# A three-layer hybrid kernel on one core: the expert blocks load their last operand group in the next section, and four pieces of side work are split

### Which function is being tuned?

```python
q = (x @ qw + qb).reshape(B, S, N_HEADS, HEAD_DIM).transpose(0, 2, 1, 3)
k = (x @ kw + kb).reshape(B, S, N_KV, HEAD_DIM).transpose(0, 2, 1, 3)
v = (x @ vw + vb).reshape(B, S, N_KV, HEAD_DIM).transpose(0, 2, 1, 3)
scores = jnp.einsum('bhqd,bhkd->bhqk', q, k) / np.sqrt(HEAD_DIM).astype(np.float32)
attn = jax.nn.softmax(scores, axis=-1)
out = jnp.einsum('bhqk,bhkd->bhqd', attn, v)
return out @ ow + ob
...
h = jax.nn.gelu(jnp.einsum('ecd,edf->ecf', padded_x, w1), approximate=False)
out_padded = jnp.einsum('ecf,efd->ecd', h, w2)
```

### What was edited?

There are two parts. First, the operands of the last group (18 transfers) are no longer loaded at the end of a section but by SyncE at the opening of the next one; the wait for them stands ahead of the first maxima that read them. The setup section loads three groups and no longer four. Second, the pieces mix, q, kv and v are cut into two halves on TensorE: before, the piece stood between the maxima and the first part of the values; now the first half follows the first part of the values, and the second half follows the second score pair. The wait for bank 7 moves with the first half; the signal that a piece is done follows the second half. A q or kv projection is cut by columns (256 and 256 of 512), mix and v by tiles. The engines that read the pieces are unchanged.

```diff
--- before.py
+++ after.py
@@ -898,11 +898,18 @@
                 done, value = read_by(piece)
                 pe.wait_ge(F[done] if isinstance(done, str) else done, value)
 
-        def piece_tensor(pe, piece, tail, more, spare=False):
+        SPLIT = ("mix", "q", "kv", "v")
+
+        def piece_tensor(pe, piece, tail, more, spare=False, half=None):
             kind, c = piece
             bank = bank_of(piece, spare)
             s = slice(c * HALF, (c + 1) * HALF)
-            tiles = range(4 * c, 4 * c + 4)
+            tiles, cols, eighth = range(4 * c, 4 * c + 4), slice(0, HALF), range(NT)
+            if half is not None:
+                tiles = tiles[2 * half:2 * half + 2]
+                cols = slice(half * HALF // 2, (half + 1) * HALF // 2)
+                s = slice(c * HALF + cols.start, c * HALF + cols.stop)
+                eighth = range(4 * half, 4 * half + 4)
 
             def part(j):
                 return PS[:, bank, (j % 4) * P:(j % 4 + 1) * P]
@@ -920,7 +927,8 @@
                 pe.wait_ge(F["aT"], 2)
                 for j in tiles:
                     ins = pe.matmul(part(j), aT[:, j, :], f_ow[:, :], start=True, stop=True)
-                ins.then_inc(F["op"], 1)
+                if half != 0:
+                    ins.then_inc(F["op"], 1)
             elif kind == "source":
                 for j in tiles:
                     pe.wait_ge(F["nrm"], j + 1)
@@ -939,16 +947,21 @@
                 ins.then_inc(ln_t, 1)
             elif kind == "q":
                 pe.wait_ge(ln_zT, 2)
-                pe.matmul(PS[:, bank, :], f_qw[:, :], zT[:, s], start=True, stop=True).then_inc(F["q"], 1)
+                ins = pe.matmul(PS[:, bank, cols], f_qw[:, :], zT[:, s], start=True, stop=True)
+                if half != 0:
+                    ins.then_inc(F["q"], 1)
             elif kind == "kv":
                 pe.wait_ge(F["qf"], 2)
-                pe.matmul(PS[0:2 * KV, bank, :], f_kvw[:, :], zT[:, s], start=True, stop=True).then_inc(F["kv"], 1)
+                ins = pe.matmul(PS[0:2 * KV, bank, cols], f_kvw[:, :], zT[:, s], start=True, stop=True)
+                if half != 0:
+                    ins.then_inc(F["kv"], 1)
             elif kind == "v":
                 pe.wait_ge(F["kvf"], 2)
-                for j in range(NT):
+                for j in eighth:
                     ins = pe.transpose(PS[:, bank, j * 2 * KV:(j + 1) * 2 * KV], kvf[:, j * P:(j + 1) * P],
                                        ident[0:2 * KV, 0:2 * KV])
-                ins.then_inc(F["vt"], 1)
+                if half != 0:
+                    ins.then_inc(F["vt"], 1)
             elif kind == "count":
 
                 pe.wait_ge(F["sel"], 6)
@@ -1195,7 +1208,7 @@
                     sp.dma_start(k_op[rows, u, :], src_).then_inc(ld[u], 16)
 
         def operands_loaded(sp):
-            for u in range(F_KV):
+            for u in range(F_KV - 1):
                 sp.wait_ge(ld[u], 16 * SLOT_LOADS)
 
 
@@ -1309,6 +1322,8 @@
                         shift_tensor(pe, k)
                         turned.append(("shift", k))
                     elif n != "tokens":
+                        if (k, n) == (F_KV - 2, 0):
+                            pe.wait_ge(ld[F_KV - 1], 16 * SLOT_LOADS)
                         if (k, n) == (F_KV - 1, 0):
                             pe.wait_ge(ld[0], 16 * SLOT_LOADS)
                         maxima_tensor(pe, (k + 1) % F_KV, k, n)
@@ -1319,14 +1334,22 @@
                     pe.wait_ge(F["shl"], 16 * SHIFT_LOADS * u)
                 scores(g, 0)
                 maxima(2 * g)
-                if g < len(beside) and beside[g]:
-                    if beside[g][0] in BANKED:
+                piece = beside[g] if g < len(beside) else None
+                split = piece and piece[0] in SPLIT
+                if piece and not split:
+                    if piece[0] in BANKED:
                         bank_read(pe, turned)
-                    piece_tensor(pe, beside[g], tail, more)
-                    turned.append(beside[g])
+                    piece_tensor(pe, piece, tail, more)
+                    turned.append(piece)
                 if g:
                     values(g - 1, 0)
+                if split:
+                    bank_read(pe, turned)
+                    piece_tensor(pe, piece, tail, more, half=0)
                 scores(g, 1)
+                if split:
+                    piece_tensor(pe, piece, tail, more, half=1)
+                    turned.append(piece)
                 maxima(2 * g + 1)
                 if g:
                     values(g - 1, 1)
@@ -1357,16 +1380,20 @@
                 sp.wait_ge(F["sc"], REP * STEPS * (u + 1))
                 operands_sync(sp, u)
 
+            operands_sync(sp, F_KV - 1)
             shift_sync(sp, 1, 0)
             if not more:
                 shift_sync(sp, 2, 1)
                 shift_sync(sp, 3, 2)
+                sp.wait_ge(ld[F_KV - 1], 16 * SLOT_LOADS)
                 return
             if not tail:
+                sp.wait_ge(ld[F_KV - 1], 16 * SLOT_LOADS)
                 parts_sync(sp)
                 operands(0)
             shift_sync(sp, 2, 1)
             if tail:
+                sp.wait_ge(ld[F_KV - 1], 16 * SLOT_LOADS)
                 parts_sync(sp)
                 operands(0)
             else:
@@ -1376,8 +1403,8 @@
                 operands(1)
             operands(2)
             shift_sync(sp, 0, 3)
-            operands(3)
             operands_loaded(sp)
+            sp.wait_ge(ld[F_KV - 1], 16 * SLOT_LOADS)
             sp.wait_ge(F["shl"], 16 * SHIFT_LOADS * F_KV)
 
         def attention_scalar(act, tail, more):
```

### What does the profiler show before the change?

One profiled execution on the slowest core, in us unless ns is written; L12 is line 12 of the kernel. 1 busy time (PEld: TensorE's weight loads), 2 busy tenths in 40 slices (PEclk: granted clock), 3 DMA queues, 4 the chain that ended last, 5 costly groups with the idle time before them and its releaser, 6 DMA issues.

```text
span 3891.0 us, 67165 instructions
## 1 busy us (share of the span) xinstructions
PE 3253.6 (84%) x23946; PEld 1866.0 (48%) x23946; DVE 2830.4 (73%) x8223; ACT 1915.5 (49%) x3607; POOL 976.7 (25%) x938
## 2 busy tenths in 40 slices
PE   4777776388898898987998989999479898898987
PEld 4666766122225234255676767767222225234255
DVE  4877878688885877724787878787688894876823
ACT  2333332078783765842333333333168684775852
POOL 3544544110110201000554545455110110200000
PEclk7777776599999999998999999999689999999998
DMA  2010110200010000000000000000200000010000
GB/s 63 1 33 1 33 33 1 64 18 20 2 33 5 14 24 1 2 1 34 1 1 2 1 1 1 1 1 1 64 18 19 3 30 8 5 33 1 2 1 22
DMA packets 65613, 58.04 MB, mean 15 GB/s; under 512 B 15040, under 2 KB 49152, under 8 KB 65280
## 3 DMA queue, kind: packets, MB, share of 16 engines
q1 hardware_dynamic: 65280, 53.78, 5.1%
HBM read 41.03 MB, written 12.19 MB: 14 GB/s over the span
## 4 chain that ended last, share of the span: by engine, by line
PE 59%; DVE 23%; issue 6%; ACT 6%; POOL 2%; SPq 2%; DMA 1%; PEldq 0%; DVEq 0%; another core or an unknown queue 0%; ACTq 0%; PEld 0%; POOLq 0%
DVE mpart L1231 11%; PE ps L1298 8%; PE ps L1701 6%; PE ps L1415 6%; PE ps L1673 6%; PE ps L1426 6%; PE ps L1286 5%; PE ps L1216 5%; PE ps L1687 3%; DVE work L689 3%; PE ps L1588 3%; ACT probs L1400 2%; DVE best L686 2%; PE ps L587 2%; PE ps L563 2%
## 5 line engine op out<-in xcount | busy, mean ns | idle before, releaser
L1231 DVE TENSOR_REDUCE mpart<-ps 128x1 f32<-128x512 f32 x2048 | 1256.7, 681 | 187.6 <-PE ps L1216 175.3
L1400 ACT ACTIVATE probs<-ps 128x512 f32<-128x512 f32 x2048 | 1112.5, 597 | 437.5 <-PE ps L1286 392.5
L1298 PE MATMUL ps<-probs,v_aug 128*32 128x256 f32 x8192 | 665.5, 398 | 20.9 <-ACT attT L1392 11.5
L1216 PE MATMUL ps<-k_op,q_op 62*128 62x512 bf16 x2048 | 423.4, 410 | 168.4 <-DVE mpart L1231 131.1
L1286 PE MATMUL ps<-q_op,k_op 64*128 64x512 bf16 x2048 | 409.8, 397 | 86.6 <-SPq L150 40.4
L1726 ACT ACTIVATE c_p<-ps,c_shift 128x128 f32<-128x128 f32 (+7 forms) x256 | 189.8, 742 | 562.9 <-DVE c_shift L1762 562.8
L1464 DVE SCALAR_TENSOR_TENSOR src<-ps,wt,src 128x128 f32<-128x128 f32 x512 | 144.2, 345 | 419.7 <-PE ps L1426 419.7
L1817 POOL TENSOR_TENSOR c_p<-c_p,c_rec 128x128 f32<-128x128 f32 (+7 forms) x256 | 293.7, 1148 | 236.5 <-DVE c_rec L1769 235.7
L1286 PEld LDWEIGHTS ps<-q_op,k_op 64*128 64x128 bf16 x2048 | 99.0, 93 | 529.5 <-ACT probs L1400 400.8
L1298 PEld LDWEIGHTS ps<-probs,v_aug 128*32 128x32 f32 x8192 | 164.3, 108 | 311.9 <-issue 224.7
L1701 PEld LDWEIGHTS ps<-c_pT,c_v 128*128 128x128 f32 x2304 | 286.3, 192 | 55.5 <-issue 55.5
(11 more groups left out here) (250 smaller groups left out, 4692.8 us busy)
## 6 DMA issues: line engine op xcount, KB each, us to landing
q_op<-q_dram SPq DMA_DIRECT2D x384, 32.0 KB
v_win<-v_dram SPq DMA_DIRECT2D x32, 320.0 KB, 6.9
q_dram<-q_part SPq DMA_DIRECT2D x24, 256.0 KB, 2.1
k_op<-k_dram SPq DMA_DIRECT2D x64, 48.0 KB
v_dram<-v_tok SPq DMA_DIRECT2D x4, 512.0 KB, 3.4
f_w<-in_L_ffn_w SPq DMA_DIRECT2D x2, 1024.0 KB
k_op<-k_dram SPq DMA_DIRECT2D x64, 32.0 KB
q_op<-sh SPq DMA_DIRECT2D x128, 4.0 KB, 1.7
```

What stands on the lines that cost most here:

```text
L1216: pe.matmul(PS[:, MAX_AT + (i + r) % MAX_BANKS, :], q_op[rows, 2 * u + p, qt * P:(qt + 1) * P], k_op[rows, u, half * HALF:(half + 1) * HAL ...
L1231: dve.tensor_reduce(mpart[:, col:col + 1], PS[:, MAX_AT + (i + r) % MAX_BANKS, :], AX, ALU.max).then_inc(F["mxd"], 1)
L1298: ins = pe.matmul(PS[32 * h:32 * h + 32, 6, cols], v_aug[:, kt, u, :], probs[:, g % 2, h, cols], start=(kt == 0 and part == 0), stop=(kt = ...
L1400: act.activation(probs[:, g % 2, h, :], PS[:, i % SCORE_BANKS, :], ACT.Exp, scale=scale).then_inc(F["p"], 1)
```

### How fast was the old version?

| | |
|---|---|
| time, median of 3 runs | 3903.98 us (3901.24 to 3905.99) |
| profiled execution | 3893.71 us, span 3891.0 us |
| busy: TensorE (PE) | 3253.6 us, 84% |
| busy: VectorE (DVE) | 2830.4 us, 73% |
| busy: ScalarE (ACT) | 1915.5 us, 49% |
| busy: GpSimd (POOL) | 976.7 us, 25% |
| chain that ended last | PE 59%, DVE 23%, issue 6%, ACT 6%, SyncE's queue (SPq) 2% |
| mean granted clock of TensorE | 0.907 |

### What was expected?

TensorE was taken to set the pace where the pieces run, and whoever finishes last to set the section ends. The terms 8 + 9 + 1 - 1 gave about 17 us off, 3887 us, range 3873 to 3899.

### Did it help?

Run time stayed within half a per cent, down by 0.35%.

| | before | after |
|---|---|---|
| time, median | 3903.98 us | 3891.03 us |
| ratio | | 0.9965, 95% interval 0.9954 to 0.9975 |
| profiled span | 3891.0 us | 3881.5 us |
| TensorE busy | 3253.6 us | 3263.6 us |
| VectorE busy | 2830.4 us | 2830.0 us |

A forecast was written before the change was run, and what follows sets the result against it.

The forecast's parts named there:

- Section ends: End of the first batch's section in two expert blocks: restart 2 to 4 us after ScalarE's copy, about 8 us off.
- Moving 18 transfers to the opening: Opening of the next section: the moved transfers have most of a section before they are read; no cost counted.
- Hidden waits: TensorE ahead of projections: value matmuls put before the wait hide most of 14.9 us in three groups, some 9 us off.
- a few tenths a section go to extra weight loads: TensorE in sections with split pieces: extra weight loads cost a few tenths a section, 1 us in the sum.
- Mix, predicted 1 us less: Mix piece in the expert blocks: splitting it gives 1 us more off, where ScalarE's gaps also shrink.
- its risk: VectorE's maxima: 18 mix and v pieces each delay it 0.9 us, section ends give 4 us; about 3916 us; slower 0.05.

### Why was the prediction right in direction and near in size, and wrong in its parts?

The prediction was 3887 us; the time became 3891.03 us (ratio 0.9965, 13.7 us less). **Main cause:** the last operand group's 18 loads no longer hold up the end of the first batch's section in each of the two expert blocks. With that part alone, all pieces whole, the kernel took 0.9960 of the time before (0.9946 to 0.9973), and VectorE's starts moved by 6.7 and 7.5 us at exactly those two places, 14.2 us. The split of the pieces alone took 0.9992 (0.9982 to 1.0002): it gave nothing that the timing can show. By stages, the stretches between VectorE's paired starts, it is 1.6 us slower; 14.2 - 1.6 = 12.6 us agrees with the 13.7 us timed.

- *Section ends, predicted 8 us, measured 14.2 us.* The mechanism and the place were right: only the first batch's sections, not those with experts. The size was off because the restart (TensorE's first matmul of the next section) was put 2 to 4 us after ScalarE's last copy, judged by the 2.4 us between the loads' last issue and the restart. Those 2.4 us contained the landing of the last load, which the trace of the kernel before has at 964.02 us, 1.6 us after the issue. With the loads moved TensorE restarts 0.83 to 0.87 us after the copy.
- *Moving 18 transfers to the opening costs nothing, predicted and right.* They are issued beside the opening's matmuls, from 961.44 us on, and with the loads alone moved the stages of mix and projections keep their length to 0.01 us.
- *Hidden waits, predicted 9 us.* TensorE's waits for ScalarE's copies zT, qf and kvf ahead of the q, kv and v projections did vanish, from 14.9 to 4.6 us, the rest being the setup sections, whose pieces are not split. The prediction put the 0.36 us ahead of a q projection into these 14.9 us; it belongs to two more groups, q and kv waiting only until ScalarE has read the piece before out of bank 7, 1.4 us each, which vanished too. With whole projections merely moved behind the first part of the values, the stages are about 11 us shorter and the kernel took 0.9962 of the time before (0.9949 to 0.9976). So hiding the waits is worth somewhat more than the prediction said.
- *The failed step: "a few tenths a section go to extra weight loads".* The prediction took about 1 us in all off for the halves. A q projection cut in two occupies TensorE for 1.26 us instead of 1.06 us, and the score pair between the halves takes 0.32 us instead of 0.22 us: 0.30 us a piece, not a few tenths a section. With five such pieces in a section (two of q, two of kv, one of v), the 2.0 us that whole pieces in a later place give shrink to 0.67 us (2.00 - 0.67 = 1.33 us, 0.27 us a piece). Of about 11 us the split keeps 3.6 us. How much of the 0.30 us is the halves' own weight loads, which the prediction named, no run separates.
- *Mix, predicted 1 us less, measured 5.2 us more.* This is the other step that failed. VectorE reads mix in the middle of its row maxima. It waited for mix 4 times before, 6.5 us in all, and 16 times after, 16.3 us; the twelve new waits are two in each of the six sections. With mix alone split it waits 0.71 and 0.86 us, and each section with mix is 0.72 us (four sections) or 1.16 us (two) longer. The prediction had this as its risk, priced at 0.9 us a piece for mix and v; it came true for mix at 0.36 to 0.58 us a piece, and v was not measured alone.
- The forecast of 17 us came near by luck: the section ends gave 6 us more and the split 10 to 11 us less than was said of them, and the two errors partly cancelled.

How much of mix's loss is the halves' own cost and how much VectorE's delay was not separated by a run.

### What carries over to other kernels?

At a point where all engines meet, find who arrives last and then the second last: the gain of removing the last is the distance between the two, and the time from the last one's issue to the restart includes its landing. Here the last load landed at 964.02 us and the copy ended at 957.29 us, 6.73 us apart, and TensorE's wait fell by 6.66 us. To hide a wait of an engine that sets the pace, reorder before cutting: a whole piece moved behind work that was ready gave 2.0 us a section, and the same pieces cut in two gave 0.67 us, as each cut here cost TensorE about 0.3 us. Ask also who reads the result, and whether that engine still has work ahead of the read: mix, which VectorE reads in the middle of its own stream, cost 0.72 to 1.16 us a section by ending later.

### What did the runs show of the hardware?

- Loading 128 columns of fp32 weights (f_qw) took 189 ns in the median, against 92 ns for 128 columns in bf16 (q_op, k_op). The type is not all that counts: 128 columns of fp32 for a transpose (z) took 141 ns. The Trainium skill, in "TensorE: Matmul & The Clock Gate", section "LDWEIGHTS (loading the stationary operand)", puts the time at the columns divided by 1.2, which makes an estimate of 107 ns; the bf16 loads lie near it, the fp32 loads of f_qw don't, and here the measurement decides.
- After a section's last work, ScalarE's copy, TensorE was running again in 0.84 us, against 2.4 us from the last load's issue (962.38 to 964.79 us) where loads came last. Of these the landing took 1.6 us (962.38 to 964.02 us), and the small loads of q_op from sh took 1.7 us from issue to landing. The Trainium skill, in "DMA: Bandwidth & Descriptors", section "Anatomy of one DMA — SWDGE (gpsimd) path", gives a fixed cost of about 2.0 us for transfers issued by GpSimd, most of it the confirmation of the last write; SyncE's transfers here are somewhat below it.
- The windowed attention ahead of the first expert block, which no kernel here changes, took 667.4 us in the profiled execution before, 671.4 us after and 680.2 us with the whole pieces moved. The mean granted clock of TensorE in it was 0.74, 0.74 and 0.73; what made the difference no run shows. Profiled spans therefore differ by up to 13 us for reasons outside the change, and stages have to be compared instead: the kernel with the moved projections has a profiled span of 3897.0 us, longer than the kernel before, and is faster by its timings.
